# SSD stage: C times state from high and low parts, and the residual loaded into the result's place

## The diff under test

The state (after each update) and C (after each transposition) are split: ScalarE writes `st_hi` and `ct_hi`, GpSimd `st_lo` and `ct_lo`, and `Y_off` becomes two calls of `product`. The state's own update stays one fp32 product. To make room, `res` goes (the residual is loaded into `rr` once the stored result has left it), `xdec` moves into `pre`, `g_f` gets a tensor of its own with `g_lo` written in its place, and `wdt` is allocated over all partitions.

```diff
 sync, step:
-                if not first:
-                    sp.wait_ge(s_rr, g)
-                sp.dma_start(res[:], t["x_rows"][bass.ds(g * P, P), :]).then_inc(s_lr, 16)
...
                     sp.dma_start(t["x1"][bass.ds(g * P - P, P), :], rr[:]).then_inc(s_out, 16)
+                    sp.wait_ge(s_out, 16 * g)
+                sp.dma_start(rr[:], t["x_rows"][bass.ds(g * P, P), :]).then_inc(s_lr, 16)
 gpsimd:
             pool.wait_ge(s_const, 7)
+            pool.wait_ge(s_sthi, 1)
+            nc.gpsimd.tensor_tensor(st_lo[:], state[:], raw(st_hi[:]), ALU.subtract).then_inc(s_stlo, 1)
...
+            def parts(c):
+                pool.wait_ge(s_cthi, c + 1)
+                nc.gpsimd.tensor_tensor(ct_lo[:], bct[:, NS:2 * NS], raw(ct_hi[:]), ALU.subtract).then_inc(s_ctlo, 1)
 gpsimd, step:
+                    pool.wait_ge(s_stlo, g + 1)
                     nc.gpsimd.tensor_tensor(state[:], state[:], ek[:].unsqueeze(2).broadcast_to([P, NH, HD]),
                                             ALU.mult).then_inc(s_sd, 1)
                 if not first:
                     inverse_deviation(nc, pool, mv[:], rstd[:], const[:], s_mv, s_eps, s_rstd, g)
                 if left:
+                    pool.wait_ge(s_sthi, g + 2)
+                    nc.gpsimd.tensor_tensor(st_lo[:], state[:], raw(st_hi[:]), ALU.subtract).then_inc(s_stlo, 1)
+                    parts(g + 1)
                     pool.wait_ge(s_ghi, g + 1)
                     nc.gpsimd.tensor_tensor(g_lo[:], g_f[:], raw(g_hi[:]), ALU.subtract).then_inc(s_glo, 1)
                     skip_and_decay(g + 1)
 scalar:
+            def c_high(c):
+                act.wait_ge(s_bct, c + 1)
+                nc.scalar.activation(ct_hi[:], bct[:, NS:2 * NS], ACT.Copy).then_inc(s_cthi, 1)
+
+            def state_high(c):
+                act.wait_ge(s_sa, 2 * c + 2)
+                nc.scalar.activation(st_hi[:], state[:], ACT.Copy).then_inc(s_sthi, 1)
 scalar, step:
                     turned_copy(g + 1)
+                    state_high(g)
                 act.wait_ge(s_g, g + 1)
...
                 nc.scalar.activation(g_hi[:], g_f[:], ACT.Copy).then_inc(s_ghi, 1)
                 if left:
+                    c_high(g + 1)
                     x_copy(g + 1, 0)
 tensor, step:
-                if first:
-                    pe.wait_ge(s_const, 7)
-                else:
-                    pe.wait_ge(s_sa, 2 * g)
+                pe.wait_ge(s_stlo, g + 1)
                 pe.wait_ge(s_rel, g + 1)
+                pe.wait_ge(s_ctlo, g + 1)
                 for i in range(2):
-                    ins = pe.matmul(pd[:, i], bct[:, NS:2 * NS],
-                                    state[:, i * half:(i + 1) * half].rearrange("p h d -> p (h d)"),
-                                    start=True, stop=True)
+                    part = lambda v: v[:, i * half:(i + 1) * half].rearrange("p h d -> p (h d)")
+                    ins = product(pe, pd[:, i], (ct_hi[:], ct_lo[:]), (part(st_hi), part(st_lo)))
                 ins.then_inc(s_yoff, 1)
 vector:
-                if not first:
-                    dve.wait_ge(s_out, 16 * g)
...
-                tt(rr[:], pc[:], res[:], ALU.add).then_inc(s_rr, 1)
+                tt(rr[:], pc[:], rr[:], ALU.add).then_inc(s_rr, 1)
```

More of the change, by code:

```diff
@@ L165, in _ @@
             batch(0)
-            sp.dma_start(wdt[:, 0:DI], t["x_wdt"]).then_inc(s_early, 16)
-            sp.dma_start(wdt[:, DI:DI + NH], t["dtw"]).then_inc(s_early, 16)
+            sp.dma_start(wdt[0:NH, 0:DI], t["x_wdt"]).then_inc(s_early, 16)
+            sp.dma_start(wdt[0:NH, DI:DI + NH], t["dtw"]).then_inc(s_early, 16)
             for n, name in enumerate(("dtb", "a_log", "d_skip")):
@@ L360, in ssd_phase @@
         k = Kit(nc, ctx, "ssd")
+        start = nc.sbuf_base
         BC = NH + 2 * NS
@@ L364, in ssd_phase @@
         wx_hi, wx_lo = (k.sb(n, [P, IT, DI], F32R) for n in ("wx_hi", "wx_lo"))
-        wb_hi, wb_lo = (k.sb(n, [P, IT, ROW], F32R) for n in ("wb_hi", "wb_lo"))
+        wb_hi, wb_lo = (k.sb(n, [P, IT, BC], F32R) for n in ("wb_hi", "wb_lo"))
         wo_hi, wo_lo = (k.sb(n, [P, IT, DM], F32R) for n in ("wo_hi", "wo_lo"))
@@ L369, in ssd_phase @@
         z_raw = k.sb("z_raw", [P, IT, P])
-        res = k.sb("res", [P, DM])
         bcd = k.sb("bcd", [P, ROW])
@@ L373, in ssd_phase @@
         xf = k.sb("xf", [P, NH, HD])
-        xdec = k.sb("xdec", [P, NH, HD])
         state = k.sb("state", [P, NH, HD])
-        g_hi, g_lo = k.sb("g_hi", [P, IT, P], F32R), k.sb("g_lo", [P, IT, P], F32R)
+        st_hi, st_lo = k.sb("st_hi", [P, NH, HD], F32R), k.sb("st_lo", [P, NH, HD], F32R)
+        ct_hi, ct_lo = k.sb("ct_hi", [P, NS], F32R), k.sb("ct_lo", [P, NS], F32R)
+        g_hi, g_f = k.sb("g_hi", [P, IT, P], F32R), k.sb("g_f", [P, IT, P])
+        g_lo = nc.alloc_sbuf_tensor_at("ssd_g_lo", [P, IT, P], F32R, offset=nc.sbuf_base - 4 * DI)
         rr = k.sb("rr", [P, DM])
@@ L385, in ssd_phase @@
         keep = k.sb("keep", [P, NCH])
-        dtw = wdt[:, DI:DI + NH]
+        dtw = wdt[0:NH, DI:DI + NH]
         dtb, a_pos, d_skip = (per_head[:, i] for i in range(3))
@@ L407, in ssd_phase @@
         decay, mix = (pre[:, i * HP:(i + 1) * HP].rearrange("p (h l) -> p h l", h=NH) for i in range(2))
-        xs, xd, y, g_f = (pre[:, 2 * HP + i * DI:2 * HP + (i + 1) * DI].rearrange("p (h d) -> p h d", h=h)
-                          for i, h in enumerate((NH, NH, NH, IT)))
+        xs, xd, y, xdec = (pre[:, 2 * HP + i * DI:2 * HP + (i + 1) * DI].rearrange("p (h d) -> p h d", h=NH)
+                           for i in range(4))
         stage = lambda i: pre[:, i * DI:(i + 1) * DI]
@@ L436, in ssd_phase @@
         s_sd, s_sa = k.sem("state_decayed"), k.sem("state_half_added")
+        s_sthi, s_stlo = k.sem("state_hi_ready"), k.sem("state_lo_ready")
+        s_cthi, s_ctlo = k.sem("C_hi_ready"), k.sem("C_lo_ready")
         s_yT, s_g, s_ghi, s_glo = k.sem("y_transposed"), k.sem("gated"), k.sem("g_hi_ready"), k.sem("g_lo_ready")
@@ L527, in skip_and_decay @@
                     pool.wait_ge(s_st, c)
-                nc.gpsimd.tensor_tensor(xdec[:], xs[:], ed[:, 1].unsqueeze(2).broadcast_to([P, NH, HD]),
+                nc.gpsimd.tensor_tensor(xdec, xs[:], ed[:, 1].unsqueeze(2).broadcast_to([P, NH, HD]),
                                         ALU.mult).then_inc(s_xdec, 1)
+            def parts(c):
+                pool.wait_ge(s_cthi, c + 1)
+                nc.gpsimd.tensor_tensor(ct_lo[:], bct[:, NS:2 * NS], raw(ct_hi[:]), ALU.subtract).then_inc(s_ctlo, 1)
             def step(g, slot, turn, first, left):
@@ L544, in step @@
                     skip_and_decay(g + 1)
+            parts(0)
             skip_and_decay(0, True)
@@ L561, in turned_copy @@
                 act.wait_ge(s_t2, c + 1)
+                if not isinstance(c, int) or c:
+                    act.wait_ge(s_ctlo, c)
                 nc.scalar.activation(bct[:], BCT, ACT.Copy).then_inc(s_bct, 1)
@@ L604, in _ @@
             x_weights(0)
+            act.wait_ge(s_const, 7)
+            nc.scalar.activation(st_hi[:], state[:], ACT.Copy).then_inc(s_sthi, 1)
             act.wait_ge(s_wdt, 1)
@@ L614, in _ @@
             turned_copy(0)
+            c_high(0)
             for i in (6, 7):
@@ L765, in _ @@
             for kt in range(IT):
-                ins = pe.matmul(WDT[:, kt * NH:(kt + 1) * NH], wdt[:, bass.ts(kt, P)], dtw, start=True, stop=True)
+                ins = pe.matmul(WDT[:, kt * NH:(kt + 1) * NH], wdt[0:NH, bass.ts(kt, P)], dtw, start=True, stop=True)
             ins.then_inc(s_wdt, 1)
@@ L895, in _, with residual_sum @@
             mixed(0)
-            def residual_sum(g, first=False):
-                if not first:
-                    dve.wait_ge(s_out, 16 * g)
+            def residual_sum(g):
                 dve.wait_ge(s_op, g + 1)
                 dve.wait_ge(s_lr, 16 * (g + 1))
-                tt(rr[:], pc[:], res[:], ALU.add).then_inc(s_rr, 1)
+                tt(rr[:], pc[:], rr[:], ALU.add).then_inc(s_rr, 1)
             def statistics(g):
@@ L913, in step @@
                 if not first:
-                    residual_sum(g - 1, isinstance(g, int) and g == 1)
+                    residual_sum(g - 1)
                 dve.wait_ge(s_yoff, g + 1)
@@ L939, in step @@
                 if not first:
-                    dve.wait_ge(s_glo, g)
+                    dve.wait_ge(s_op, g)
                 tt(g_f[:].rearrange("p k n -> p (k n)"), pd[:, 0:2].rearrange("p q n -> p (q n)"),
@@ L951, in _ @@
             dve.wait_ge(s_ghi, NCH)
-            tt(g_lo[:], g_f, raw(g_hi[:]), ALU.subtract).then_inc(s_glo, 1)
+            tt(g_lo[:], g_f[:], raw(g_hi[:]), ALU.subtract).then_inc(s_glo, 1)
             residual_sum(NCH - 1)
@@ L2656, in build @@
         with nc.sbuf_tensor("pre", [P, TOK * DM // P], F32) as pre, nc.sbuf_tensor("x0", [P, 2, IT, P], F32R) as x0, \
-                nc.sbuf_tensor("wdt", [NH, DI + NH], F32) as wdt, nc.sbuf_tensor("heads", [P, 3, NH], F32) as per_head:
```

(1 more changed line is left out.)

## The program it belongs to

```python
A_cumsum = jnp.cumsum(A, axis=-1)
L = jnp.exp(segsum(A))
Y_diag = jnp.einsum('bclgn,bcsgn,bghcls,bcsghp->bclghp', C, B, L, X)
decay_states = jnp.exp(A_cumsum[..., -1:] - A_cumsum)
states = jnp.einsum('bclgn,bghcl,bclghp->bcghpn', B, decay_states, X)
...                                   # the states are carried from chunk to chunk
Y_off = jnp.einsum('bclgn,bcghpn,bghcl->bclghp', C, states, jnp.exp(A_cumsum))
Y = Y_diag + Y_off + X * D
x = layernorm(x + (Y * silu(z)) @ out_proj_w.T)
```

## Where the time went without the edit

| what | value |
|---|---|
| median of 3 runs | 2403.33 us |
| the profiled execution: its time, its span | 2397.72 us, 2396.0 us |
| granted TensorE clock, mean | 0.981 |
| PE busy / VectorE / ScalarE / GpSimd | 96% / 66% / 35% / 31% |
| stretch of the chunks, 244 to 702 us: PE busy | 453.31 of 458.00 us |
| same stretch: VectorE, ScalarE, GpSimd busy | 323.41, 115.53, 182.98 us |

### Its profile

One profiled execution on the slowest core, in us unless ns is written; L12 is line 12 of the kernel. 1 busy time (PEld: TensorE's weight loads), 2 busy tenths in 40 slices (PEclk: granted clock), 3 DMA queues, 4 the chain that ended last, 5 costly groups with the idle time before them and its releaser, 6 DMA issues.

```text
span 2396.0 us, 30727 instructions
## 1 busy us (share of the span) xinstructions
PE 2291.3 (96%) x10684; PEld 1862.0 (78%) x10684; DVE 1581.2 (66%) x2362; ACT 849.5 (35%) x1376; POOL 734.1 (31%) x538
## 2 busy tenths in 40 slices
PE   8997999999988999999999899999999999999997
PEld 6786788888866888887887688777778778888885
DVE  5556677777755956576354766667677886666665
ACT  5444222222224322232222344333344444444441
POOL 0002333333331222243121433233233543333331
PEclk9998999999998999999999999999999999999999
DMA  5645222222205001000000211222101121111110
GB/s 202 221 149 162 62 71 70 70 70 70 70 31 194 18 18 36 5 18 18 1 1 1 79 53 53 79 79 80 53 27 53 53 88 53 53 53 53 53 35 36
DMA packets 91013, 155.37 MB, mean 65 GB/s; under 512 B 6289, under 2 KB 55441, under 8 KB 84257
## 3 DMA queue, kind: packets, MB, share of 16 engines
q1 hardware_dynamic: 90912, 154.07, 19.1%
HBM read 114.20 MB, written 39.85 MB: 64 GB/s over the span
## 4 chain that ended last, share of the span: by engine, by line
PE 59%; DVE 6%; issue 2%; ACT 1%; POOL 1%; DMA 1%; SPq 0%; POOLq 0%; DVEq 0%; ACTq 0%
PE attn_pvk L972 4%; PE attn_pvk L974 4%; PE attn_pvk L973 4%; PE attn_pq L972 2%; PE attn_pq L973 2%; PE attn_pq L974 2%; PE attn_po L972 2%; PE attn_po L973 2%; PE attn_po L974 2%; PE attn_pv L972 2%; PE attn_pv L973 2%; PE attn_pv L974 2%; PE attn_pv L86 2%; PE attn_pv L88 2%; PE attn_pv L87 2%
## 5 line engine op out<-in xcount | busy, mean ns | idle before, releaser
L2357 DVE TENSOR_TENSOR moe_a_lo<-moe_up_raw,moe_a_hi 128x512 fp32r<-128x512 f32 x192 | 182.8, 968 | 154.9 <-ACT moe_a_hi L1820 154.8
L1702 POOL TENSOR_TENSOR moe_h_lo<-moe_c_t,moe_h_hi 128x512 fp32r<-128x512 f32 x96 | 128.5, 1339 | 354.9 <-ACT moe_h_hi L1820 354.9
L972 PE MATMUL attn_pvk<-moe_b_hi,moe_a_hi 128*128 128x512 f32 x512 | 200.5, 392 | 14.0 <-ACT moe_c_last L1946 6.0
L974 PE MATMUL attn_pvk<-moe_b_hi,moe_a_lo 128*128 128x512 f32 x512 | 199.4, 389 | 0.0
L973 PE MATMUL attn_pvk<-moe_b_lo,moe_a_hi 128*128 128x512 f32 x512 | 199.3, 389 | 0.0
L1820 ACT ACTIVATE moe_c_t<-attn_pvk 128x512 f32<-128x512 f32 x192 | 113.2, 596 | 185.5 <-PE attn_pvk L974 183.8
L1097 POOL TENSOR_TENSOR ffn_h_lo<-ffn_h_f,ffn_h_hi 128x512 fp32r<-128x512 f32 x64 | 89.9, 1404 | 266.0 <-ACT ffn_h_hi L1150 266.0
L1293 DVE SCALAR_TENSOR_TENSOR acc<-attn_pvk,ffn_wts,acc 128x512 f32<-128x512 f32 x128 | 91.2, 749 | 89.0 <-PE attn_pvk L88 88.7
L1872 ACT ACTIVATE moe_c_t<-moe_c_t 128x512 f32<-128x512 f32 x96 | 60.4, 629 | 241.7 <-DVE moe_c_t L2429 241.7
L1820 ACT ACTIVATE moe_a_hi<-moe_up_raw 128x512 fp32r<-128x512 f32 x192 | 116.0, 624 | 56.4 <-POOL moe_up_raw L1672 56.4
L972 PEld LDWEIGHTS attn_pvk<-moe_b_hi,moe_a_hi 128*128 128x128 f32 x512 | 96.1, 188 | 37.9 <-issue 11.3
(11 more groups left out here) (491 smaller groups left out, 6509.5 us busy)
## 6 DMA issues: line engine op xcount, KB each, us to landing
moe_up_raw<-in_e_up SPq DMA_DIRECT2D x28, 1024.0 KB, 5.6
moe_dn_raw<-in_e_dn SPq DMA_DIRECT2D x28, 512.0 KB, 3.5
xh<-in_out_hi SPq DMA_DIRECT2D x32, 256.0 KB, 2.6
zs<-in_out_z SPq DMA_DIRECT2D x32, 256.0 KB, 3.2
xl<-in_out_lo SPq DMA_DIRECT2D x32, 256.0 KB, 3.4
ssd_z_raw<-zs SPq DMA_DIRECT2D x16, 512.0 KB, 3.8
in_w_raw<-in_in_w SPq DMA_DIRECT2D x4, 1024.0 KB, 7.3
x<-xh SPq DMA_DIRECT2D x8, 512.0 KB, 4.2
```

Source lines behind the costliest of these rows:

```text
L972: pe.matmul(out, lh, rh, start=first, stop=False, skip_group_check=True)
L974: return pe.matmul(out, ll, rh, start=False, stop=True, skip_group_check=True)
L1702: tt(h_lo[:, m, tok], src, raw(h_hi[:, m, tok]), ALU.subtract).then_inc(s_hlo, 1)
L2357: tt_(a_lo[q][:], src, raw(a_hi[q][:]), ALU.subtract).then_inc(s_alo, 1)
```

## On the chip

New time over old: 1.0068, so slower.

The changed kernel took 2418.61 us (median of 6 runs, 2418.01 to 2419.62) against 2402.47 us for the kernel before (6 runs, 2399.47 to 2404.47): ratio 1.0068, 95% interval [1.0055, 1.0081], 16.1 us slower. The profiled execution took 2419.06 us, its span is 2417.4 us.

What follows compares the result with a forecast made beforehand. TensorE was taken to bound the middle of the SSD stage. A 1.25 us stall net of 0.33 saved gives 0.9 us in 15 chunks, 13.5 us, less 0.3 in the last: 2416 us, between 2402 and 2424.

Steps and rivals of the forecast that it cites:

- TensorE bounds the stage, with no wait in a middle chunk: Middle of the SSD stage: TensorE sets the time, running its products back to back, with no row of a middle chunk waiting.
- The split product takes off 0.33 us per chunk, 5.3 us in all, if nothing else moves: C times state on TensorE: six fp32r passes take 1.55 us instead of 1.88, saving 0.33 us in each of 16 chunks.
- One more hold of 2.2 us and one of 0.3, against 1.24 us to spare, so a stall of 1.25 us ahead of the sums: VectorE's dt chain under three GpSimd subtractions: added holds total 2.5 us, less 1.24 us slack; TensorE stalls about 1.25 us.
- 0.9 us net per chunk, 13.5 us in all: Per chunk: TensorE's stall net of the 0.33 us saving costs 0.9 us in 15 chunks, 13.5 us.
- Some 1 us at the start may be hidden: Start of the stage: some 1 us of the added copies may be hidden.
- the other side: GpSimd's holds on the dt chain: stall stays within its slack, saving stands whole, 2398 us; faster by over 0.2% got 0.13.
- the first condition: In the dt chain: VectorE's small operations slip between GpSimd's, so the stall stays within its slack; saving whole at 2398 us.
- The second condition: On GpSimd: the subtractions start too late to hit the dt chain, so the saving stands whole at 2398 us.

## Looking back

### Why the time rose, and what the prediction made of it

The change made the kernel 16.1 us slower (2402.47 to 2418.61 us) because the new low parts are subtracted on GpSimd exactly while VectorE runs a chain of tiny dependent operations, the chain for dt. While GpSimd subtracts, the operation of VectorE that starts meanwhile ends only with the subtraction: operations of 16 elements per partition that take 0.17 us alone took 2.34, 0.38 and 2.32 us under subtractions of 2.40, 0.46 and 2.39 us. Before the change one such hold fell into the chain, now three do. The scaled dt and the masked C·B at its end come too late, and TensorE, which had no wait in a middle chunk, waits 1.03 us in each ahead of the sums of a. A chunk takes 30.52 us in place of 29.47.

That this is the main cause is shown, not only argued: with the same work on every engine, but the two subtractions moved behind the chain into a stretch where VectorE stands idle, the kernel took 2397.46 us against 2400.09 us before, a chunk 29.26 us, and the wait was gone.

The 15 steps from chunk to chunk make 15.8 of the 16.1 us. How much the start adds is not settled: in the profiled execution it was 2.9 us longer than before, which would bring the sum to 18.7, but the kernel before spreads over 5 us from run to run.

The Trainium skill, "SBUF — State Buffer", section "Who interferes with whom", says that VectorE and GpSimd share one pair of ports, and that whoever issues first holds it for the whole instruction while the other fully blocks. It counts in a VectorE instruction with two SBUF inputs, against a GpSimd instruction that reads SBUF, and one in a two-port mode, which `tensor_scalar` can enter; one with at most one SBUF input outside these modes is spared. The trace agrees: `tensor_tensor` and `tensor_scalar` from SBUF were held, while before the change VectorE's product of y with the decays, which reads one operand from PSUM, took its usual 1.23 us during GpSimd's scaling of X by the decays:

```profile
428.30 3.95 POOL L528 TENSOR_TENSOR ssd_xdec<-pre,ssd_ed 128x1024 f32<-128x1024 f32 x1
431.13 1.23 DVE L916 TENSOR_TENSOR pre<-ssd_pd,ssd_ed 128x1024 f32<-128x1024 f32 x1
```

The steps of the prediction, one by one:

- *TensorE bounds the stage, with no wait in a middle chunk.* Right: busy 206.30 of 206.30 us in seven chunks before.
- *The split product takes off 0.33 us per chunk, 5.3 us in all, if nothing else moves.* Right in kind, too large, as something else did move. The passes themselves came out as forecast: 1.55 us to the end of the last (439.05 to 440.60) where it was 1.88. But a chunk gains only 0.21 us with the subtractions out of the way (29.47 to 29.26), or 0.22 by the step from the fp32 product put back (30.75 to 30.52). The prediction left out that the heads' products behind the passes also need the mix matrix. Before, they began 0.44 to 0.45 us after its end in all 15 chunks after the first; in the changed kernel it is 0.15 us in every one of them, the same as in the first chunk, where the trace names the mix matrix as what released them. They begin 0.26 us after the last pass and not 0.23, and take 3.60 us to the next product where they took 3.52. The view of waits shows nothing of it, as the last pass counts as busy until then.
- *One more hold of 2.2 us and one of 0.3, against 1.24 us to spare, so a stall of 1.25 us ahead of the sums.* Right in mechanism, and the total is right in size, but partly by luck. The added holds were shorter, 2.34 us in place of 2.5 (2.17, 0.20 and 2.15 us now, 2.18 before). The slack was shorter as well, 1.14 us in place of 1.24, as TensorE begins the sums 0.10 us after the masked C·B has ended (458.82 to 458.92). From the start of the last product before to the start of the sums it is 1.40 us (457.52 to 458.92) where such products follow each other in 0.23, so 1.17 us are lost, of which the view of waits counts 1.03. The first two sums behind the wait then take 0.30 us where they took 0.22. Against the kernel with the subtractions moved a chunk is 1.26 us longer (29.26 to 30.52).
- *0.9 us net per chunk, 13.5 us in all.* Mis-sized: it is 1.05, so 15.8 us in 15 chunks, because the gain was smaller by 0.1 us.
- *Some 1 us at the start may be hidden*, and the sum leaves it out. It was not hidden: the first subtraction held VectorE, and TensorE's first projection waited 4.19 us where it had waited 2.04. In the kernel with the subtractions moved, a memset in place of the first one made the start 1.00 us shorter (31.22 to 30.22); by the medians it took off 1.5 us (2397.46 to 2395.98), which the spread of the runs leaves uncertain.
- *The residual's load* has no term in the sum, and it needs none. That part alone gave 2399.10 us against 2400.09, ratio 0.9994 [0.9984, 1.0004].

So 2416 us was forecast and 2418.61 measured. Of the other side, the first condition, that VectorE's operations slip between GpSimd's, did not come true: at the end of each subtraction only the held operation is let through, and the next one is held by the next subtraction. The second condition, subtractions too late to hit the chain, is what moving them brought about. The 2397.46 us measured then lie near the 2398 forecast for that side by luck: the kernel before ran at 2400.09 us beside it, so 2.6 us were gained, and not 5.3.

### What to carry to other kernels

When work is moved to an idle engine, ask what runs beside it: in this kernel a chain of tiny dependent operations on VectorE with their inputs in SBUF lost up to 2.17 us of a GpSimd instruction of 2.40 us each time one started under it, though the operation itself needed 0.17 us. Place GpSimd's work where VectorE waits for something else; here the same subtractions cost 1.26 us per chunk in one place of the program and nothing that shows in the other. A held operation counts as busy, so look at the shortest and longest time of one line (0.174 and 2.323 us here) and not at idle time. And a gain on the bounding engine is capped by the slack of the next thing it waits for: of 0.33 us saved, 0.21 remained.

### What the runs showed of the hardware that was not expected

The start of the stage, from TensorE's first product to the clamp of the first exponents, is not a fixed length for a fixed delay. The first subtraction held TensorE's first projection back in three kernels alike (a wait of 4.19 to 4.20 us where it was 2.04), but it lengthened the start from 30.29 us (211.56 to 241.85) to 33.19 in the changed kernel, and only to 31.22 with the subtractions late and 31.11 with the fp32 product again. In the first ten microseconds the granted clock was 0.50 (the 1.2 GHz level) in all three, with TensorE busy for 5.74, 5.79 and 5.61 us. In the second ten it was 0.82 in the first of these and 0.96 in the other two; between the levels of 1.2 and 2.4 GHz that makes, as an estimate from these shares, 3.6 us and 0.8 us at the lower one. What set the changed kernel apart was not tried.
